# A graph network kernel: some tiles of the first aggregation fetched row by row by SyncE

### What is the reference?

```python
# layer 0: mean over the incoming edges, then a dense product
msg_sum = segment_sum(h[src], dst, num_segments=n)
deg = segment_sum(ones, dst, num_segments=n)
agg = msg_sum / maximum(deg, 1.0)[:, None]
x = layernorm(x + concatenate([h, agg], axis=1) @ W.T + b)
# layer 1: attention over the incoming edges, 8 heads
xp = (x @ W).reshape(n, HEADS, C)
alpha = leaky_relu(a_src[src] + a_dst[dst] + a_edge, 0.2)
attn = softmax of alpha over the edges of one dst
out = segment_sum(xp[src] * attn[:, :, None], dst, num_segments=n)
y = x + out.reshape(n, HEADS * C) + bias
x = layernorm(x + (layernorm of y) * gamma + beta)
```

### Which lines change?

A tile in `sent_tiles` is left out by GpSimd. SyncE reads the tile's source node numbers into registers, sixteen at a time, and issues one transfer of 1 KB per edge into a buffer of two tiles, two rows in each tile slot, beginning 68 slots ahead of the tile. TensorE waits for the 128 transfers and takes the rows from that buffer. `range(72, 831, 64)` holds the tiles 72, 136, ..., 776, twelve in number. The column of ones behind the rows is written once.

```diff
--- before.py
+++ after.py
@@ -163,6 +163,7 @@
         x1_new = carve(2, D)
         x1T = carve(D)
         x_wide = carve(2, WIDE)
+        sent = carve(2, XROW)
         x1_bias, x1_beta = carve(2, D), carve(2, D)
         bias_all, beta_all = carve(D), carve(D)
         rdeg, sd, rsd, nmr, var = (carve(2) for _ in range(5))
@@ -193,6 +194,12 @@
 
         TURN_X, DRAIN, MIX, TURN_AGG, PRODUCT, MOMENTS, NORM, TURN_X1, PROJECT, COPY_WIDE, TABLES = -6, 1, 2, 2, 4, 5, 6, 7, 9, 10, 8
         TAIL = 14
+        SENT_EVERY, SENT_FIRST, ROWS_A_SLOT, SENT_LEAD = 64, 72, 2, 68
+        sent_tiles = list(range(SENT_FIRST, USED, SENT_EVERY))
+
+        def pool_tiles(b):
+
+            return sum(t not in sent_tiles for t in range(BATCH * b, min(BATCH * (b + 1), USED)))
         turn_order = sorted([(CLOSES[c] + lag, c, kind) for c in range(BLOCKS)
                              for kind, lag in ((XT, TURN_X), (AGGT, TURN_AGG), (X1T, TURN_X1))])
         turn_no = {(kind, c): n for n, (_, c, kind) in enumerate(turn_order)}
@@ -221,6 +228,7 @@
             x1_stored = [psem(f"x1_stored{p}") for p in range(2)]
             wide_stored = [psem(f"wide_stored{p}") for p in range(2)]
             zeros_out = psem("adst_zeroed")
+            rows_sent = [psem(f"rows_sent{p}") for p in range(2)]
             block = phase.enter_context(nc.Block())
 
             def due(t, lag):
@@ -243,6 +251,7 @@
                                allow_small_or_imprecise_dtypes=True)
                 nc.gpsimd.memset(ones[:, :], 1.0)
                 nc.gpsimd.memset(v_edge[:, :], 0.0)
+                nc.gpsimd.memset(sent[:, :, D:XROW], 1.0)
                 nc.gpsimd.memset(ring[:, :, :, D:XROW], 1.0).then_inc(made, 1)
 
                 for t in range(USED):
@@ -253,6 +262,8 @@
                         pool.wait_ge(prep_copied, 2)
                     if t % BATCH == 0:
                         wait(pool, summed, BATCH * (b - SLOTS0 + 1))
+                    if t in sent_tiles:
+                        continue
                     nc.gpsimd.indirect_dma_start(
                         out=ring[:, r, t % BATCH, 0:D], out_offset=None, in_=x[:, :],
                         in_offset=bass.IndirectOffsetOnAxis(ap=srcT[:, t:t + 1], axis=0),
@@ -305,8 +316,26 @@
                 sp.wait_ge(prep_copied, 8)
                 sp.dma_start(bases_dram[:, :], base_row[:, :]).then_inc(stored, 16)
 
+                def send_rows(n, tile, first):
+
+                    if first == 0 and n >= 2:
+                        sp.wait_ge(summed, sent_tiles[n - 2] + 1)
+                    if first % GROUP == 0:
+                        _, values = nc.values_load_multi_w_load_instructions(
+                            ints[tile % P:tile % P + 1, 0, tile // P, first:first + GROUP], engines=(ENGINE.SP,), min_val=0, max_val=N - 1,
+                            skip_runtime_bounds_check_because="they are source nodes, all below N")
+                        held[:] = values
+                    for e in range(first, first + ROWS_A_SLOT):
+                        sp.dma_start(sent[e:e + 1, n % 2, 0:D], x[bass.ds(held[e % GROUP], 1), :]).then_inc(rows_sent[n % 2], 16)
+
+                held = []
                 for t in range(USED + TAIL):
                     s, k = t // GROUP, t % GROUP
+                    n = (t + SENT_LEAD - SENT_FIRST) // SENT_EVERY
+                    if 0 <= n < len(sent_tiles):
+                        first = ROWS_A_SLOT * (t + SENT_LEAD - sent_tiles[n])
+                        if 0 <= first < P:
+                            send_rows(n, sent_tiles[n], first)
                     if k == 11 and s + 2 < GROUPS:
                         sp.wait_ge(te_ready, 2 * s + 2)
                         load_edges(s + 2)
@@ -441,14 +470,19 @@
                             pe.wait_ge(made, 3)
                         b, r = t // BATCH, t // BATCH % SLOTS0
                         if t % BATCH == 0:
-                            pe.wait_ge(gathered[r], 16 * (BATCH * (b // SLOTS0) + min(BATCH, USED - t)))
+                            pe.wait_ge(gathered[r], 16 * sum(pool_tiles(o) for o in range(r, b + 1, SLOTS0)))
                             pe.wait_ge(hot_ready, b + 1)
+                        source = ring[:, r, t % BATCH, 0:D + 1]
+                        if t in sent_tiles:
+                            n = sent_tiles.index(t)
+                            pe.wait_ge(rows_sent[n % 2], 16 * P * (n // 2 + 1))
+                            source = sent[:, n % 2, 0:D + 1]
                         for c in blocks_of(t):
                             if t == OPENS[c]:
 
                                 wait(pe, staged_ready, c - 2)
                             at = strip_at(t, c)
-                            last = nc.tensor.matmul(SUM[c % 3][:, 0:D + 1], strips[:, t % STRIPS, at:at + P], ring[:, r, t % BATCH, 0:D + 1],
+                            last = nc.tensor.matmul(SUM[c % 3][:, 0:D + 1], strips[:, t % STRIPS, at:at + P], source,
                                                     start=(t == OPENS[c]), stop=(t == CLOSES[c]))
                         last.then_inc(summed, 1)
```

### Where does the old version spend its time?

The page is one execution under the profiler, slowest core; times in us unless marked ns, Lnnn a source line. Parts: engine busy times, 40 slices in busy tenths (PEclk is TensorE's granted clock), DMA queues, the critical chain, the costliest instruction groups (busy, mean ns, idle before and its releaser), DMA issues.

```text
span 2294.2 us, 27465 instructions
## 1 busy us (share of the span) xinstructions
PE 1867.0 (81%) x8742; PEld 1525.2 (66%) x8742; DVE 944.3 (41%) x2460; ACT 480.4 (21%) x929; POOL 1709.8 (75%) x1677
## 2 busy tenths in 40 slices
PE   5999999998999999987477878777777877876875
PEld 4877777877877777875355656656665665665654
DVE  5221112121212111112266566656666656656665
ACT  1211211111221111211022222222222222122222
POOL 6777777777777777775777777777777777777770
PEclk9999999999999999998697888898798788789888
DMA  7565555555555555653444444444444444444441
GB/s 187 161 161 150 160 159 145 159 157 150 161 160 151 157 155 149 161 157 95 127 117 128 116 123 134 120 129 122 127 120 125 124 124 127 116 125 125 123 117 37
DMA packets 299640, 312.03 MB, mean 136 GB/s; under 512 B 190489, under 2 KB 246055, under 8 KB 299496
## 3 DMA queue, kind: packets, MB, share of 16 engines
q0 software_dynamic: 79776, 221.35, 35.5%
q1 hardware_dynamic: 218150, 87.19, 14.6%
q10 hardware_dynamic: 1570, 1.71, 0.3%
HBM read 282.60 MB, written 27.45 MB: 135 GB/s over the span
## 4 chain that ended last, share of the span: by engine, by line
POOL 24%; PE 11%; issue 8%; DVE 5%; DMA 4%; ACT 1%; DVEq 0%; POOLq 0%
POOL arena L751 24%; PE bank L845 9%; DMA arena<-xp_dram,srcT 4%; DVE arena L897 1%; PE bank L813 0%; DVE arena L923 0%; PE bank L819 0%; DVE arena L927 0%; ACT arena L867 0%; PE bank L825 0%; PE bank L826 0%; PE bank L827 0%; DVE arena L987 0%; DVE arena L989 0%; DVE arena L983 0%
## 5 line engine op out<-in xcount | busy, mean ns | idle before, releaser
L751 POOL DMA_INDIRECT arena<-xp_dram,srcT x831 | 910.7, 1096 | 271.4 <-issue 241.4
L256 POOL DMA_INDIRECT arena<-in_x,srcT x831 | 797.3, 959 | 261.4 <-issue 233.6
L845 PE MATMUL bank<-arena 128*128 128x264 f32 x2622 | 748.1, 438 | 42.8 <-DVE arena L897 42.5
L451 PE MATMUL bank<-arena 128*128 128x257 f32 x2622 | 672.0, 396 | 54.3 <-DMA arena<-in_x,srcT 51.9
L845 PEld LDWEIGHTS bank<-arena 128*128 128x128 f32 x2622 | 545.0, 218 | 147.7 <-issue 52.6
L451 PEld LDWEIGHTS bank<-arena 128*128 128x128 f32 x2622 | 486.8, 196 | 132.8 <-DMA arena<-in_x,srcT 70.7
L561 DVE TENSOR_TENSOR arena<-iota,relS 128x300 f32<-128x300 f32 x208 | 97.6, 471 | 520.2 <-PE bank L451 518.4
L897 DVE TENSOR_TENSOR arena<-arena 128x1280 f32<-128x1280 f32 x167 | 245.9, 1473 | 0.0
L819 PE MATMUL bank<-ident,arena 128*128 128x128 f32 x56 | 21.3, 381 | 141.8 <-DVE arena L927 141.7
L387 PEld LDWEIGHTS bank<-v_edge,arena 128*128 128x128 f32 x832 | 115.6, 201 | 6.9 <-ACT arena L496 0.7
L819 PEld LDWEIGHTS bank<-ident,arena 128*128 128x128 f32 x56 | 8.9, 159 | 162.8 <-DVE arena L927 162.3
(11 more groups left out here) (145 smaller groups left out, 1654.2 us busy)
## 6 DMA issues: line engine op xcount, KB each, us to landing
arena<-in_edge_attr SPq DMA_DIRECT2D x51, 512.0 KB, 4.9
arena<-adst_dram SPq DMA_DIRECT2D x896, 1.0 KB
arena<-in_x,srcT POOLq DMA_INDIRECT x831, 2.8
arena<-xp_dram,srcT POOLq DMA_INDIRECT x831, 2.8
arena<-seg_dram SPq DMA_DIRECT2D x56, 192.0 KB
xp_dram<-arena SPq DMA_DIRECT2D x49, 132.0 KB
x_bias_dram<-arena SPq DMA_DIRECT2D x49, 128.0 KB, 2.0
x_beta_dram<-arena SPq DMA_DIRECT2D x49, 128.0 KB, 2.9
```

Source lines behind the costliest of these rows:

```text
L256: nc.gpsimd.indirect_dma_start(out=ring[:, r, t % BATCH, 0:D], out_offset=None, in_=x[:, :], in_offset=bass.IndirectOffsetOnAxis(ap=srcT[: ...
L451: last = nc.tensor.matmul(SUM[c % 3][:, 0:D + 1], strips[:, t % STRIPS, at:at + P], ring[:, r, t % BATCH, 0:D + 1], start=(t == OPENS[c]), ...
L751: nc.gpsimd.indirect_dma_start(out=rows[:, t % HELD, :], out_offset=None, in_=xp_dram[:, :], in_offset=bass.IndirectOffsetOnAxis(ap=srcT[: ...
L845: last = nc.tensor.matmul(SUM[c % 3][:, 0:XROW], strips1[:, t % SPAN_TILES, at:at + P], rows[:, t % HELD, :], start=(t == OPENS[c]), stop= ...
```

### How long did it take before?

| | before |
|---|---|
| median of 3 timed runs | 2301.03 us (2298.28 to 2304.08) |
| the profiled execution's own time | 2296.06 us |
| its span | 2294.2 us |
| first aggregation, first gather to last gather issued | 11.5 to 1060.7 us |
| GpSimd busy, whole span | 1709.8 us (75%) |
| TensorE matmul busy, whole span | 1867.0 us (81%) |
| VectorE / ScalarE busy | 944.3 us (41%) / 480.4 us (21%) |

### What was predicted before the run?

SyncE was to become the bound: 128 x 0.50 + 8 x 3.5 = 92 us plus near 10 per sent tile; 43 + 12 x 102 = about 1265 us, 267 late; 2301 + 265 is about 2560 us, range 2470 to 2660.

### Faster or slower?

Slower: a run takes 7.4% more time than it did.

| | before | after |
|---|---|---|
| median | 2301.44 us (2298.28 to 2304.08, 4 runs) | 2471.31 us (2467.19 to 2475.39, 4 runs) |
| ratio | 1 | 1.0739, 95% interval 1.0712 to 1.0766 |
| span of the profiled execution | 2294.2 us | 2473.6 us |
| first gather of the second aggregation | 1080.11 us | 1257.52 us |

The kernel is 170 us slower by the medians. The profiled execution after was the slowest of its four (2475.39 us), so the spans lie 179 us apart. In them the second aggregation begins 177.4 us later and lasts nearly as long as it did (2473.6 - 1257.5 = 1216.1 us against 2294.2 - 1080.1 = 1214.1 us), so all but 2 us of it arose in the first.

The account below looks back on a forecast made before the run.

Parts of the forecast that it names:

- SyncE, idle before, becomes the bound: First aggregation: one sent tile costs SyncE 102 us against 80 us of GpSimd's for 64 gathers; chance of slower 0.93.
- the price of one row: SyncE's issue of a single-row transfer with a register address: about 0.50 us, read from sixteen taking 7.80 to 8.28 us.
- SyncE's own loads and stores: SyncE's own issues in the first aggregation: near 10 us in 64 tiles, added to 92 us for a sent tile.
- SyncE's first row: Start of SyncE's loop in the first aggregation, forecast near 43 us.
- the forecast 1265 us for tile 776: First aggregation, last sent tile complete: 43 + 12 x 102 = about 1265 us, a delay of 267 us.
- The register loads: On SyncE ahead of each burst of sixteen rows: sixteen loads take 3.5 us, eight such groups per sent tile.
- The gain that vanished: GpSimd in the first aggregation: twelve skipped gathers save at best 12 x 1.25 = 15 us.
- The other side: SyncE keeps up, under 80 us per sent tile with its own work; kernel takes 2288 us; chance of faster 0.05.

### Why was the prediction right, and which term was mis-sized?

**The main cause, forecast and shown.** The forecast was that SyncE, idle before, becomes the bound, because a sent tile (128 rows and their row numbers) costs it more time than the 80 us in which GpSimd issues 64 gathers. It does. In the trace of the changed kernel SyncE spends 94.3 us per sent tile without a pause; TensorE waits for the rows at each of the twelve tiles, 239.1 us in all, and 12 x (94.3 - 80) = 172 us is about the loss of 170 us (2301.44 to 2471.31 us). With the row numbers fixed in the program, so that the register loads and address instructions fell away and 1,536 transfers of the same size stayed (of other rows of x), the kernel took 2281.8 us; with a quarter of the loads removed, and the address instructions of the rows that reuse a number, 2365.65 us. The cause is SyncE's time for loading row numbers and issuing rows, not the traffic.

**The size: the row was priced too high.** The forecast was 2560 us in a range of 2470 to 2660; 2471.31 us lies 1.3 us above its lower end, and two of the four runs (2467.19 and 2467.84 us) lie below it, so that it came inside the range was luck. The mechanism was right; the loss was forecast as 259 us and is 170. The step that missed is the price of one row, taken as 0.50 us from the bursts of the second aggregation. Such a burst moves 32 pieces of 32 bytes per transfer, a row is one piece of 1 KB, and the two lines of the instruction differ (min/median/max ns; L803 is in the trace after, in the second aggregation):

```profile
L803 SPq DMA_DIRECT2D arena<-adst_dram x896: 315/316/1370, 1258.2 to 2412.2; - x180
```

```profile
L329 SPq DMA_DIRECT2D arena<-in_x x1536: 224/228/309, 48.3 to 1179.9; - x192
```

The row's issue takes 228 ns on SyncE instead of 316. With its two address instructions and what lies between them a row takes 0.40 us within a burst of sixteen, instead of 0.50. Per sent tile the forecast had 64 us for rows, 28 for loads and 10 for SyncE's own loads and stores, together 102. Measured are 94.3 us: 8 x 3.57 = 28.6 for the loads, 10.1 for SyncE's own issues (121 us in all in this stretch), and the remaining 55.6 for the rows, 0.43 us each on the average over everything. So the rows account for -8.4 us per tile and the other two terms for +0.7. Over twelve tiles the whole is 12 x (94.3 - 102) = -92 us, and SyncE's first row came at 48 instead of 43 us, +5: -87 us. That is the gap of 84 us between the forecast 1265 us for tile 776 (rounded down from 1267) and TensorE's resumption at 1181.3 us. The forecast's total was rounded as well, from 2566 to 2560 us.

**The register loads were priced nearly right.** They were read from a hole of 3.5 us between two issues of the second aggregation. Here the hole is 3.8 us, of which the load instruction takes 3.57 in the median. Loading 12 numbers instead of 16 shortened that instruction to 2.77 us: 0.20 us for each number, and only the remaining 0.35 us of the instruction is fixed. The Trainium skill, Runtime: NRT & Kernel Launch, section Instruction fetch mechanics, puts a register load at about 200 ns each, even in bulk. By that, an estimate for sixteen is 3.2 us. The trace agrees, with 0.20 us for a number and 3.57 us for sixteen, here for numbers that lie in the core's own memory.

**The gain that vanished.** The twelve skipped gathers are worth the 12 x 1.25 = 15 us that were forecast as the best case: with row numbers fixed in the program, and so no loads, the second aggregation began 15.9 us earlier than before. In the changed kernel they are worth next to nothing. With the skipping undone alone the second aggregation began at 1258.27 us instead of 1257.52, because GpSimd idles 191.4 us for TensorE anyhow.

**The other side didn't happen, and the runs show what it would take.** It was that loads and rows together stay under 80 us per tile, by loads under 1 us a group and rows of 0.45 us, with 2288 us as its time (2301 less its own 15 us of saved gathers would be 2286). The rows did come in at 0.43 us, but the loads took 3.57 us a group and overlapped with nothing of SyncE's. With eight tiles instead of twelve, one in every 96 and begun 92 slots ahead, the same work per tile fits, and the kernel took 2290.23 us, ratio 0.9955 (0.994 to 0.9971).

**Not seen in the forecast: SyncE's delay reaches further than the rows.** The forecast named only the rows as what TensorE would wait for. With nobody waiting for them and all tiles gathered by GpSimd, the kernel still took 2446.75 us, since the loads of edge attributes queue behind the rows in SyncE's program (165.6 us of TensorE's waits, 44 times). A second small thing: after its last wait TensorE finds a full ring and runs faster than GpSimd's pace. From tile 776 to the second aggregation it took 1257.5 - 1181.3 = 76.2 us instead of 1080.1 - 999.5 = 80.6 us before. So a delay of 181.8 us at tile 776 (999.5 to 1181.3 us) became 177.4 us at the second aggregation.

### What carries over to other kernels?

Before work is moved to an engine because it idles, add up its issue time for that work, register loads included, over the stretch in which it must be done, and compare it with the pace of the present bound: here 94 us against 80 us decided between a loss of 170 us and, with eight tiles, one in every 96 slots, a gain of 10. The Trainium skill, DMA: Bandwidth & Descriptors, section Issuing engines are not separate DMA queues, says that starting transfers from more engines only saves the sequencers' initiating time, usually small against the transfer. In this kernel it was not small: 0.43 us to issue a row of 1 KB and 0.22 us to load its number, where TensorE went on 1.4 us after the start of the last row's issue (1179.9 to 1181.3 us), and it decided the time. And an engine that also issues the loads of others passes its delay on to everything behind it in its program (here 165.6 us of waits for edge attributes), so removing the one visible wait moves the loss instead of ending it.

### What did the runs show of the hardware?

- The instruction that loads row numbers from the core's memory into registers of SyncE took 3.57 us for sixteen and 2.77 us for twelve, 0.20 us for each number, about as much as the issue of the 1 KB transfer itself (228 ns).
- The issue time of a transfer differed with its shape at equal bytes: 228 ns for one piece of 1 KB, 316 ns for 32 pieces of 32 bytes, both 1 KB.
- The granted clock of TensorE in the stretch from 500 to 700 us was 0.87 of full speed, against 0.98 in the same stretch before. Within it, TensorE did nothing from 502 to 517 us, waiting for rows, at a granted clock of 0.50 (1.2 GHz); from 530 to 590 us it worked without a long wait at 1.00 (2.4 GHz). From 518 to 525 us, right after that wait, its aggregation matmuls took 635 ns in the median, from 530 to 590 us 380. Over the whole aggregation the mean shows no cost: 394 ns in the mean against 396 before.

```profile
500.00:700.00 200.00, 183.73 (x941) 152.57 (x940) 39.44 (x131) 40.29 (x98) 151.81 (x159) 0.98 0.57 155
```

```profile
500.00:700.00 200.00, 148.60 (x750) 124.20 (x750) 31.37 (x102) 32.29 (x78) 126.35 (x133) 0.87 0.50 135
502.00:517.00 15.00, 0.00 (x0) 0.00 (x0) 0.00 (x0) 0.00 (x0) 4.73 (x5) 0.50 0.46 124
530.00:590.00 60.00, 58.29 (x306) 49.26 (x306) 12.48 (x40) 12.80 (x31) 45.48 (x48) 1.00 0.56 150
```

The first row is of the kernel before, the others of the changed kernel: stretch, its length, then the busy time and instructions of TensorE, its weight loads, VectorE, ScalarE and GpSimd, the granted clock, the DMA share and GB/s.
